# Row maxima of the last batch element in one pass over 128 rows, with keys and queries placed beside the bias by DMA

## The chip, the cores and the metric

The kernel runs on the 8 cores of one Trainium2 chip, every core on its own 4 of the 32 batch elements; the cores exchange nothing. The metric is device time in microseconds (us) of the slowest core.

## The reference, cut to what matters

A token selection, an attention with eight heads, and a mixture of experts. The change touches the attention alone:

```python
h = tok(x)                         # the 187 best of 375 tokens, each times its gate
q, k, v = split(layernorm(h) @ qkv_w.T + qkv_b)          # 8 heads of 8 features
attn = normalised(q) @ normalised(k).T * exp(logit_scale)
attn = softmax(attn + bias[None], axis=-1)  # bias[h, l, m]: an MLP of sign(l-m)*log1p(|l-m|)
h = h + (attn @ v) @ proj_w.T + proj_b
h = h + experts(layernorm(h))      # top 2 of 8 experts, gelu
```

The softmax subtracts each row's maximum of attn + bias. The kernel computes the logits once to get these maxima and once more, transposed and with the maximum folded into the query's row, for the exponentials.

## The kernel before, in words

**Tiling.** The 187 selected tokens of an element stand in two tiles of 94 and 93 (HALF = 94, padded length LQ = 188). Eight heads stand in two groups (g) of four; a head has a quarter (32 partitions, QW) of the 128 partitions. `transpose_heads(b)` (L1231) turns the stacked queries and keys of element b into two PSUM views, `t1_view[0]` (queries) and `t1_view[1]` (keys). ScalarE copies the queries to `qT1` (`queries_turned`, L490). The keys go to `kT`, which has four copies of the columns, one for each head hh of the group, and zeros outside the head's own quarter: DVE copies the quarters of heads 0 and 1 (`transposed_keys`, L835, semaphore `t1_out`, 2 for each element), ScalarE those of heads 2 and 3 (`keys_turned`, L494, semaphore `t1_act`, 2 for each element).

**Row maxima.** `row_max(b, n)` (L1251), n = 0 to 7, does two heads of one tile of 94 rows: one matmul adds the bias (96 rows of `bias_q` against `flip16`, an anti-diagonal of ones; L1266), the second the product of queries and keys (128 rows of `kT`, zeros included; L1268), both over 2 x 187 columns into a half of the PSUM tensor `s1`. DVE takes the maxima (`split_max`, L846). `bias_q` is a sheared read of the distance table `bias_scratch` in device memory. `queries_less_max` (L1271) turns the queries that now carry the negated maximum, `logits(b, u)` (L1281, u = 0 to 7) computes the logits again, with `kT` as the stationary operand, ScalarE takes the exponentials (`exps`, L507), `weigh` (L1301) multiplies by the values.

**Order.** Each engine's program is one list written out by hand; semaphores order it across engines. TensorE's list interleaves the row maxima of element b + 1 with the logits and `weigh` of element b. Around the change it reads (L1500 to L1548): `logits(1, 6)`, `transpose_heads(3)`, `queries_less_max(2, 0)`, `logits(1, 7)`, the row maxima 4 to 7 of element 2 between `logits(2, 0)` to `(2, 2)` and the four `weigh(1, .)`, `queries_less_max(2, 1)`, `logits(2, 3)`; then `row_max(3, 0)`, `row_max(3, 1)`, `outputs_back(1)`, and so on to `row_max(3, 7)`, `queries_less_max(3, 1)`, `logits(3, 3)`, `outputs_back(2)`. DVE's list has `transposed_keys(3, 0)` and `(3, 1)` between `split_max(2, 5)` and `split_max(2, 6)` (L1107), ScalarE's has `keys_turned(3)` between `exps(2, 0)` and `exps(2, 1)` (L631).

**DMA.** SP issues nearly all transfers. Its last load is `w2` (L296); after it SP does nothing until the outputs (L306), which wait for the end of the experts' stage.

Of the kernel before, what the change touches and what calls it, by code (L numbers as in the profile page):

```python
# [40 lines left out]
POOL_TILES = 7  # L41
NEWTON = 3
GATES = 9
MAXTILES = 2 * max(count for _, count in CHUNKS)


# [15 lines left out]
def tiles(c):  # L62

    return 2 * CHUNKS[c][1]


def roots(c):

    return NEWTON if c < 2 else RSQRT


def normed(c):

    return sum(4 * tiles(k) + 3 + roots(k) for k in range(c))


def passed(eng, sem, value):

    if value > 0:
        eng.wait_ge(sem, value)  # L80
# [8 lines left out]
def audio_tower(nc, x, small, weights, row_params, experts, w1_twice, w2_rows, b2_twice, rel_log, out):  # L89
# [7 lines left out]
    with ctx:  # L97
# [6 lines left out]
        def sem(name):  # L104
# [59 lines left out]
        qT1 = sb("qT1", [128, B, 2, LQ], f16)  # L164
        kT = sb("kT", [128, B, 2, 4, LQ], f16)
        qT2 = sb("qT2", [128, 2, LQ], f16)
        V = sb("V", [HALF, B, 2, H, QW])
        P = sb("P", [HALF, 4, 4, LQ])
        oT = sb("oT", [128, 2, LQ])
# [69 lines left out]
            t2_out s2_ready exp_done pv_done oT_out to_ready on_done onT_ready onT_out pr_ready  # L239
            h_done norm_steps xsT_ready xsT_out lg_ready gates0 gates1 gates2 th_done h_ready  # L240
            gelu_done y_ready y_read y_sum y_out y_last out_done half_ready c_small c_weights c_rows
            m2b_scaled t1_act kT_zero low0_done sooner_done low_done b2_done b2_masked y_sums spare""".split()
        S = {n: sem(n) for n in names}
        (c_rel, c_moe, c_moe2, const_pool, const_dve, ones_done, m1c_done, hid_done, dist_ready, dist_rev,
         dist_fwd, dist_low, ls_min, inv_scale, ones_set, ident16_done, rel_ready, sq_done, ln_log,
# [5 lines left out]
         onT_out, pr_ready, h_done, norm_steps, xsT_ready, xsT_out, lg_ready, gates0, gates1, gates2,  # L251
         th_done, h_ready, gelu_done, y_ready, y_read, y_sum, y_out, y_last, out_done, half_ready,
         c_small, c_weights, c_rows, m2b_scaled, t1_act, kT_zero, low0_done, sooner_done, low_done,
         b2_done, b2_masked, y_sums, spare) = [S[n] for n in names]
        gates = (gates0, gates1, gates2)
        x_loaded = [sem("x_loaded%d" % b) for b in range(B)]

# [6 lines left out]
        def _(sp):  # L264
# [28 lines left out]
            sp.dma_start(experts_p[:, :], experts).then_inc(c_moe, 16)  # L293
            sp.dma_start(w1raw[:, :, :].rearrange("p e h -> p (e h)"), w1_twice).then_inc(c_moe, 16)
            sp.dma_start(b2raw[:, :], b2_twice).then_inc(c_moe, 16)
            sp.dma_start(w2[:, :, :].rearrange("p e d -> p (e d)"), w2_rows).then_inc(c_moe2, 16)  # L296

            for m in range(2 * B):
                b, half = m // 2, m % 2
# [80 lines left out]
        def _(act):  # L380
# [247 lines left out]
            queries_turned(3)  # L628

            exps(2, 0)  # L630
            keys_turned(3)  # L631
            exps(2, 1)
            exps(2, 2)
            attention_out(1)
# [38 lines left out]
        def _(dve):  # L673
# [161 lines left out]
            def transposed_keys(b, hh):  # L835


                dve.wait_ge(t1_ready, b + 1)
                if b == 0 and hh == 0:
                    dve.wait_ge(const_dve, 1)  # L840
                if b == 2 and hh == 0:
                    dve.wait_ge(kT_zero, 2)
                q = slice(QW * hh, QW * hh + QW)
                nc.vector.tensor_copy(kT[q, b, :, hh, :], t1_view[1][q, :, :]).then_inc(t1_out, 1)

            def split_max(b, n):  # L846
                if b == B:
# [256 lines left out]
            add_attention(0)  # L1104
            split_max(2, 4)
            split_max(2, 5)
            for hh in range(2):  # L1107
                transposed_keys(3, hh)
            split_max(2, 6)
            split_max(2, 7)  # L1110
            bias_rows()
# [66 lines left out]
        def _(pe):  # L1178
# [40 lines left out]
            def queries_keys_values(b):  # L1219

                if b >= 2:
                    pe.wait_ge(t1_out, 4)
                    pe.wait_ge(t1_act, 4)
                    pe.wait_ge(qT1_out, 2)
                pe.wait_ge(xnT_out, group_of(b) + 1)
                for half in range(2):
                    last = mm(qkv_at[b][0:HALF, half * 3 * C:(half + 1) * 3 * C], xnT[:, b, half * HALF:(half + 1) * HALF],  # L1227
                              w_qkv, start=True, stop=True)
                last.then_inc(qkv_ready, 1)

            def transpose_heads(b):  # L1231

                pe.wait_ge(stack_lo, 2 * b) if b else pe.wait_ge(low0_done, 2)
                pe.wait_ge(stack_hi, 3 * (b + 1))
                pe.wait_ge(sel_out, 3)
                passed(pe, qT1_out, b)
                passed(pe, t1_out, 2 * b)
                passed(pe, t1_act, 2 * b)

                pe.wait_ge(xnT_out, 1)  # L1240
                if b == 2:
                    pe.wait_ge(qkv_out, 4)
                for qk in range(2):
                    for g in range(2):
                        for half in range(2):
                            last = nc.tensor.transpose(t1_view[qk][:, g, half * HALF:(half + 1) * HALF],
                                                       stack[:, b, half, qk, 4 * g:4 * g + 4, :].rearrange("p h w -> p (h w)"),
                                                       ident16[0:HALF, 0:HALF])
                last.then_inc(t1_ready, 1)

            def row_max(b, n):  # L1251
# [6 lines left out]
                    pe.wait_ge(qT1_out, b + 1)  # L1258
                    pe.wait_ge(t1_out, 2 * b + 2)
                if n == 1:  # L1260
                    pe.wait_ge(t1_act, 2 * b + 2)

                passed(pe, neg_max, 8 * b + n - 1)
                o = s1[0:HALF, 512 * (n % 2):512 * (n % 2) + 2 * NSEL]
                shear = HALF * (1 - half)
                mm(o.rearrange("p (h m) -> p h m", h=2), flip16[:, :],  # L1266
                   bias_q[:, 2 * j:2 * j + 2, shear:shear + NSEL], start=True, stop=False)
# [13 lines left out]
            def logits(b, u):  # L1281
# [2 lines left out]
                rows = HALF - tile  # L1284
                if u % 4 == 0:
                    pe.wait_ge(t2_out, 2 * b + g + 1)

                passed(pe, exp_done, 8 * b + u - 1)
                at, h0 = 512 * k, 4 * g + 2 * k
# [257 lines left out]
            logits(b, 4)  # L1547
            normed_outputs(b - 1)  # L1548
            pe.wait_ge(t1_out, 2 * B)
            pe.wait_ge(t1_act, 2 * B)  # L1550
            transpose_normed(0)
            logits(b, 5)
            project(b - 1)
# [5 lines left out]
            pe.wait_ge(low_done, 2)  # L1559
            pe.wait_ge(b2_masked, 2)  # L1560
            pe.wait_ge(t1_out, 2 * B)
            pe.wait_ge(t1_act, 2 * B)
            pe.wait_ge(neg_max, 8 * B)
            route(0)
            logits(b, 7)
# [81 lines left out]
```

## Time and profile before

| | |
|---|---|
| median of 3 runs | 102.87 us (102.59 to 105.76) |
| the profiled execution's own time | 102.79 us |
| its span (slowest core, 3) | 101.1 us (the cores: 100.2 to 101.1 us) |
| granted TensorE clock, mean of each core | 0.990 to 1.000 |
| busy: PE, DVE, ACT, POOL | 90%, 76%, 58%, 22% |

Times are microseconds (us) from the first instruction of the core, unless marked ns. PE is TensorE's matmul, PEld its weight load, DVE is VectorE, ACT ScalarE, POOL GpSimd, SP SyncE; a name with a q (SPq) is an engine's own queue of instructions that issue transfers or wait. L12 is line 12 of the kernel. A matmul's recorded duration contains its way through the array, so consecutive ones overlap. The chain that ended last is followed back from the last instruction, at each step to what released it or to the instruction before it on its engine.

### The profile page before, as it was taken

Reading aid. Unit: us, or ns where it says so; the run is one execution under the profiler, and the core shown is the slowest. Engines: PE = TensorE matmul, PEld = TensorE weight load, DVE = VectorE, ACT = ScalarE, POOL = GpSimd, SP = SyncE. Lnnn points to the kernel's source line nnn. Section 1 sums busy time; section 2 is a strip of 40 time slices with the busy share of each in tenths; the row PEclk is TensorE's granted clock in tenths of the full one; section 3 lists DMA queues with packets and bytes.
Section 4 is the critical chain, followed back from the end, with each engine's and each line's share of the span. In section 5 each row is a group of like instructions: output and inputs, shape, how many; then the busy total and the mean of one; then the engine's idle time right before and its main releaser. Section 6 shows DMA issues by size and latency. Waiting matters only on the chain.

```text
span 101.1 us, 2534 instructions; the slowest of 8 cores (100.2 to 101.1 us)
## 1 busy us (share of the span) xinstructions
PE 90.8 (90%) x903; PEld 68.6 (68%) x903; DVE 76.5 (76%) x271; ACT 58.1 (58%) x152; POOL 22.7 (22%) x61
## 2 busy tenths in 40 slices
PE   0999999898899699999799999997998999999950
PEld 0685499697886377557585588645846988798840
DVE  5849987999899937784657656878696699998481
ACT  2993443165575856766996656357399655547000
POOL 6670030010040000031040000000000036588880
PEclk9999999999999999999999999999999999999998
DMA  2730060698000000000000000000000000000000
GB/s 46 107 65 0 5 183 0 157 196 306 6 3 0 0 0 6 0 0 3 0 0 6 0 0 0 6 0 0 0 0 6 0 3 9 7 13 19 13 9 19
DMA packets 4514, 3.02 MB, mean 30 GB/s; under 512 B 1251, under 2 KB 4243, under 8 KB 4501
## 3 DMA queue, kind: packets, MB, share of 16 engines
q1 hardware_dynamic: 4351, 2.81, 11.1%
q10 hardware_dynamic: 150, 0.04, 0.5%
q8 instruction: 7, 0.11, 0.5%
q14 instruction: 6, 0.05, 0.2%
HBM read 2.65 MB, written 0.21 MB: 28 GB/s over the span
## 4 chain that ended last, share of the span: by engine, by line
PE 65%; DVE 19%; ACT 7%; issue 4%; POOL 1%; POOLq 0%; ACTq 0%; DVEq 0%
PE s L1292 9%; PE s L1395 7%; PE s L1266 5%; PE s L1384 5%; PE MB L1312 5%; PE s L1296 4%; PE s L1268 4%; PE s L1412 3%; PE s L1361 2%; DVE yo L983 2%; PE s L1227 2%; DVE stack L851 2%; PE s L1187 2%; PE MB L1321 1%; PE MB L1384 1%
## 5 line engine op out<-in xcount | busy, mean ns | idle before, releaser
L851 DVE TENSOR_REDUCE stack<-s 94x2 f16<-94x374 f32 x32 | 16.9, 545 | 8.8 <-PE s L1268 8.5
L512 ACT ACTIVATE P<-s 94x376 f32<-94x376 f32 (+1 forms) x32 | 15.4, 480 | 12.7 <-PE s L1296 10.6
L372 POOL TENSOR_TENSOR yw<-yw 94x256 f32<-94x256 f32 (+2 forms) x21 | 10.6, 503 | 32.7 <-DVE yw L968 31.5
L1292 PE MATMUL s<-bias_k,flip 96*94 96x376 f16 (+1 forms) x64 | 15.7, 325 | 0.1
L1395 PE MATMUL s<-ident 128*128 128x128 f16 (+1 forms) x168 | 13.3, 237 | 2.3 <-POOL ident L318 2.3
L1395 PEld LDWEIGHTS s<-ident 128*128 128x128 f16 (+1 forms) x168 | 11.8, 110 | 3.3 <-POOL ident L318 2.3
L545 ACT ACTIVATE hT<-s,experts_p 128x188 f32<-128x188 f32 x32 | 11.1, 423 | 3.7 <-PE s L1361 3.6
L1266 PE MATMUL s<-bias_q,flip 96*94 96x374 f16 x32 | 10.7, 333 | 1.2 <-ACT kT L500 0.6
L1296 PE MATMUL s<-qT,kT 128*94 128x188 f16 (+1 forms) x64 | 10.4, 243 | 0.0
L1268 PE MATMUL s<-kT,qT 128*94 128x374 f16 x32 | 10.3, 323 | 0.0
L1384 PE MATMUL s<-w,hT 128*94 128x64 f32 x96 | 10.0, 249 | 0.0
L1384 PEld LDWEIGHTS s<-w,hT 128*94 128x94 f32 x96 | 8.8, 162 | 1.4 <-issue 1.1
L1296 PEld LDWEIGHTS s<-qT,kT 128*94 128x94 f16 (+1 forms) x64 | 7.8, 122 | 2.4
L1292 PEld LDWEIGHTS s<-bias_k,flip 96*94 96x94 f16 (+1 forms) x64 | 6.7, 124 | 2.6 <-issue 0.6
L351 POOL TENSOR_TENSOR stack<-qn,stack 94x128 f16<-94x128 f32 x6 | 2.4, 423 | 26.6 <-ACT stack L479 26.6
L1361 PE MATMUL s<-xsT,w1s 128*128 128x188 f16 x64 | 7.8, 245 | 0.3 <-ACT hT L545 0.3
L1312 PE MATMUL MB<-P,V 93*32 93x188 f32 (+1 forms) x128 | 8.0, 333 | 0.0
L1266 PEld LDWEIGHTS s<-bias_q,flip 96*94 96x94 f16 x32 | 3.9, 121 | 3.7 <-DVE stack L851 1.4
L1361 PEld LDWEIGHTS s<-xsT,w1s 128*128 128x128 f16 x64 | 5.1, 101 | 1.4 <-ACT hT L545 0.7
L730 DVE SCALAR_TENSOR_TENSOR flags<-s,sc,before 125x375 f16<-125x375 f32 x9 | 5.2, 605 | 0.6 <-PE s L1187 0.6
L1312 PEld LDWEIGHTS MB<-P,V 93*32 93x32 f32 (+1 forms) x128 | 2.7, 108 | 2.6 <-issue 1.0
L968 DVE TENSOR_TENSOR yw<-s,wfull 94x512 f32<-94x512 f32 x5 | 3.4, 682 | 1.2 <-PE s L1384 1.2
(188 smaller groups left out, 169.7 us busy)
## 6 DMA issues: line engine op xcount, KB each, us to landing
bias_k<-bias_scratch SPq DMA_DIRECT2D x2, 423.0 KB, 7.1
w1raw<-w_twice_dram SPq DMA_DIRECT2D x1, 512.0 KB
bias_q<-bias_scratch SPq DMA_DIRECT2D x1, 421.5 KB, 4.5
X<-in_x_dram SPq DMA_DIRECT2D x4, 90.0 KB, 2.9
w<-w_rows_dram SPq DMA_DIRECT2D x1, 256.0 KB, 6.3
out_dram<-yo SPq DMA_DIRECT2D x4, 23.5 KB
out_dram<-yo SPq DMA_DIRECT2D x4, 23.2 KB
w_all<-weights_dram SPq DMA_DIRECT2D x1, 65.0 KB
```

What stands on the lines that cost most here:

```text
L372: nc.gpsimd.tensor_tensor(yw[:, m, 0:half, :], yw[:, m, 0:half, :], yw[:, m, half:2 * half, :], ALU.add).then_inc(y_sum, 1)
L512: nc.scalar.activation(P[0:rows, pair, 2 * k:2 * k + 2, :].rearrange("p j l -> p (j l)"), s2[0:rows, 512 * k:512 * k + 2 * LQ], ACT.Exp, s ...
L545: nc.scalar.activation(hT[:, e, 2 * b:2 * b + 2, :].rearrange("p t l -> p (t l)"), layer1[n % 4][:, 0:LQ], ACT.Gelu, bias=b1c[:, e:e + 1], ...
L851: nc.vector.tensor_reduce(stack[:, b, half, 0, 2 * j:2 * j + 2, 24:25], s1[0:HALF, 512 * (n % 2):512 * (n % 2) + 2 * NSEL].rearrange("p (h ...
L1266: mm(o.rearrange("p (h m) -> p h m", h=2), flip16[:, :], bias_q[:, 2 * j:2 * j + 2, shear:shear + NSEL], start=True, stop=False)
L1268: mm(o.rearrange("p (h m) -> p h m", h=2), qT1[:, b, g, half * HALF:(half + 1) * HALF], kT[:, b, g, hh:hh + 2, 0:NSEL], start=False, stop= ...
L1292: mm(s2[0:rows, at:at + 2 * LQ].rearrange("p (h l) -> p h l", h=2), flip16[:, 0:rows], bias_k[:, part, h0:h0 + 2, shear:shear + LQ], start ...
L1296: last = mm(s2[0:rows, at + j * LQ:at + (j + 1) * LQ], kT[:, b, g, 2 * k + j, tile * HALF:tile * HALF + rows], qT2[:, g, :], start=False, ...
L1312: last = mm(MB[QW * hh:QW * hh + QW, g * LQ:(g + 1) * LQ], V[0:rows, b, tile, 4 * g + hh, :], P[0:rows, u, hh, :], start=tile == 0, stop=t ...
L1361: last = mm(layer1[n % 4][:, 0:LQ], w1s[:, e, part, :], xsT[:, 2 * b:2 * b + 2, :].rearrange("p t l -> p (t l)"), start=part == 0, stop=pa ...
L1384: last = mm(o[:, (e - at) * C:(e - at + 1) * C], hT[:, e, m, :], w2[:, e, :], start=False, stop=True, skip_group_check=True)
L1395: mm(bank[:, 0:128], operand[:, :], operand[:, :], start=True, stop=True)
```

## The change

For element 3 alone (`MERGED = (3,)`), `row_max` no longer adds the bias and the product in two matmuls over 2 x 187 columns. It does two matmuls, one for each head, over 187 columns each, whose 128 rows hold 96 rows of bias and the 32 rows of that head's keys (`row_k`), against 96 rows of the anti-diagonal and the head's 32 rows of queries (`row_q`). Both operands are put together by DMA from SP: 4 transfers of bias and 4 of the anti-diagonal early on, ahead of the load of `w2`; and, when the keys of element 3 are turned, 4 transfers of keys, 4 of queries into the last 32 partitions, then 4 that fill `kT` (which the logits still read). DVE now copies the turned keys once, over 128 partitions, into `turned_k`; ScalarE's `keys_turned(3)` is gone. `row_max(3, 0)` waits for the 16 transfers of the first two kinds, `logits(3, 0)` for the last 4. Waits on `t1_act` count two fewer from element 3 on. The declarations of the three new semaphores are left out here.

```diff
--- before.py
+++ after.py
@@ -41,6 +41,7 @@
 POOL_TILES = 7
 NEWTON = 3
 GATES = 9
+MERGED = (3,)
 MAXTILES = 2 * max(count for _, count in CHUNKS)
 
 
@@ -72,6 +73,11 @@
 def normed(c):
 
     return sum(4 * tiles(k) + 3 + roots(k) for k in range(c))
+
+
+def turned(b):
+
+    return 2 * sum(k not in MERGED for k in range(b + 1))
 
 
 def passed(eng, sem, value):
@@ -164,6 +170,9 @@
         qT1 = sb("qT1", [128, B, 2, LQ], f16)
         kT = sb("kT", [128, B, 2, 4, LQ], f16)
         qT2 = sb("qT2", [128, 2, LQ], f16)
+        turned_k = sb("turned_k", [128, len(MERGED), 2, LQ], f16)
+        row_k = sb("row_k", [128, 4, 2, 2, LQ], f16)
+        row_q = sb("row_q", [128, 4, 2, LQ], f16)
         V = sb("V", [HALF, B, 2, H, QW])
         P = sb("P", [HALF, 4, 4, LQ])
         oT = sb("oT", [128, 2, LQ])
@@ -293,7 +303,32 @@
             sp.dma_start(experts_p[:, :], experts).then_inc(c_moe, 16)
             sp.dma_start(w1raw[:, :, :].rearrange("p e h -> p (e h)"), w1_twice).then_inc(c_moe, 16)
             sp.dma_start(b2raw[:, :], b2_twice).then_inc(c_moe, 16)
+            for half in range(2):
+                for g in range(2):
+                    sp.dma_start(row_k[0:ROWS, :, half, g, 0:NSEL],
+                                 bass.AP(bias_dram.tensor, bias_dram.offset + (2 * H + 4 * g) * RW + 1 + HALF * (1 - half),
+                                         [[1, ROWS], [RW, 4], [1, NSEL]])).then_inc(rows_filled, 16)
+            sp.wait_ge(const_pool, 10)
+            for hh in range(4):
+                sp.dma_start(row_q[0:ROWS, hh, :, :].rearrange("p g (t l) -> p (g t) l", t=2),
+                             flip16[:, :].rearrange("p (o l) -> p o l", o=1).broadcast_to([ROWS, 4, HALF])).then_inc(rows_filled, 16)
             sp.dma_start(w2[:, :, :].rearrange("p e d -> p (e d)"), w2_rows).then_inc(c_moe2, 16)
+
+            for i, b in enumerate(MERGED):
+                quads = [slice(QW * hh, QW * hh + QW) for hh in range(4)]
+                passed(sp, s1_ready, 16 * i)
+                sp.wait_ge(t1_out, 2 * b + 2)
+                for hh in range(4):
+                    sp.dma_start(row_k[ROWS:128, hh, :, :, :].rearrange("p t g l -> p t (g l)"),
+                                 turned_k[quads[hh], i, :, :].rearrange("p (o g) l -> p o (g l)", o=1)
+                                 .broadcast_to([QW, 2, 2 * LQ])).then_inc(rows_placed, 16)
+                sp.wait_ge(qT1_out, b + 1)
+                for hh in range(4):
+                    sp.dma_start(row_q[ROWS:128, hh, :, :], qT1[quads[hh], b, :, :]).then_inc(rows_placed, 16)
+                if b == 3:
+                    sp.wait_ge(kT_zero, 2)
+                for hh in range(4):
+                    sp.dma_start(kT[quads[hh], b, :, hh, :], turned_k[quads[hh], i, :, :]).then_inc(keys_placed, 16)
 
             for m in range(2 * B):
                 b, half = m // 2, m % 2
@@ -628,7 +663,6 @@
             queries_turned(3)
 
             exps(2, 0)
-            keys_turned(3)
             exps(2, 1)
             exps(2, 2)
             attention_out(1)
@@ -842,6 +876,11 @@
                     dve.wait_ge(kT_zero, 2)
                 q = slice(QW * hh, QW * hh + QW)
                 nc.vector.tensor_copy(kT[q, b, :, hh, :], t1_view[1][q, :, :]).then_inc(t1_out, 1)
+
+            def turned_keys(b):
+
+                dve.wait_ge(t1_ready, b + 1)
+                nc.vector.tensor_copy(turned_k[:, MERGED.index(b), :, :], t1_view[1]).then_inc(t1_out, 2)
 
             def split_max(b, n):
                 if b == B:
@@ -1104,8 +1143,7 @@
             add_attention(0)
             split_max(2, 4)
             split_max(2, 5)
-            for hh in range(2):
-                transposed_keys(3, hh)
+            turned_keys(3)
             split_max(2, 6)
             split_max(2, 7)
             bias_rows()
@@ -1220,7 +1258,7 @@
 
                 if b >= 2:
                     pe.wait_ge(t1_out, 4)
-                    pe.wait_ge(t1_act, 4)
+                    pe.wait_ge(t1_act, turned(1))
                     pe.wait_ge(qT1_out, 2)
                 pe.wait_ge(xnT_out, group_of(b) + 1)
                 for half in range(2):
@@ -1235,7 +1273,7 @@
                 pe.wait_ge(sel_out, 3)
                 passed(pe, qT1_out, b)
                 passed(pe, t1_out, 2 * b)
-                passed(pe, t1_act, 2 * b)
+                passed(pe, t1_act, turned(b - 1))
 
                 pe.wait_ge(xnT_out, 1)
                 if b == 2:
@@ -1258,10 +1296,19 @@
                     pe.wait_ge(qT1_out, b + 1)
                     pe.wait_ge(t1_out, 2 * b + 2)
                 if n == 1:
-                    pe.wait_ge(t1_act, 2 * b + 2)
+                    pe.wait_ge(t1_act, turned(b))
+                if n == 0 and b in MERGED:
+                    pe.wait_ge(rows_filled, 16 * 8)
+                    pe.wait_ge(rows_placed, 16 * 8 * (MERGED.index(b) + 1))
 
                 passed(pe, neg_max, 8 * b + n - 1)
                 o = s1[0:HALF, 512 * (n % 2):512 * (n % 2) + 2 * NSEL]
+                if b in MERGED:
+                    for i in range(2):
+                        last = mm(o[:, i * NSEL:(i + 1) * NSEL], row_q[:, hh + i, g, half * HALF:(half + 1) * HALF],
+                                  row_k[:, hh + i, half, g, 0:NSEL], start=True, stop=True)
+                    last.then_inc(s1_ready, 1)
+                    return
                 shear = HALF * (1 - half)
                 mm(o.rearrange("p (h m) -> p h m", h=2), flip16[:, :],
                    bias_q[:, 2 * j:2 * j + 2, shear:shear + NSEL], start=True, stop=False)
@@ -1284,6 +1331,8 @@
                 rows = HALF - tile
                 if u % 4 == 0:
                     pe.wait_ge(t2_out, 2 * b + g + 1)
+                if u == 0 and b in MERGED:
+                    pe.wait_ge(keys_placed, 16 * 4 * (MERGED.index(b) + 1))
 
                 passed(pe, exp_done, 8 * b + u - 1)
                 at, h0 = 512 * k, 4 * g + 2 * k
@@ -1547,7 +1596,7 @@
             logits(b, 4)
             normed_outputs(b - 1)
             pe.wait_ge(t1_out, 2 * B)
-            pe.wait_ge(t1_act, 2 * B)
+            pe.wait_ge(t1_act, turned(B - 1))
             transpose_normed(0)
             logits(b, 5)
             project(b - 1)
@@ -1559,7 +1608,7 @@
             pe.wait_ge(low_done, 2)
             pe.wait_ge(b2_masked, 2)
             pe.wait_ge(t1_out, 2 * B)
-            pe.wait_ge(t1_act, 2 * B)
+            pe.wait_ge(t1_act, turned(B - 1))
             pe.wait_ge(neg_max, 8 * B)
             route(0)
             logits(b, 7)
```

## Rows read from the trace of the kernel before

**Rows 1.** The profile's page: busy time by engine.

```profile
PE 90.8 (90%) x903; PEld 68.6 (68%) x903; DVE 76.5 (76%) x271; ACT 58.1 (58%) x152; POOL 22.7 (22%) x61
```

**Rows 2.** The page: the chain that ended last, share of the span by engine.

```profile
PE 65%; DVE 19%; ACT 7%; issue 4%; POOL 1%; POOLq 0%; ACTq 0%; DVEq 0%
```

**Rows 3.** That chain in order of time, 58 to 74 us: start, us, what.

```profile
58.37 0.32 PE s L1292 x2
58.70 0.16 PE s L1296 x2
58.86 0.16 PE s L1266
59.02 0.16 PE s L1268
...
66.09 0.29 PE s L1266
...
68.74 0.58 PE MB L1321 x4
...
70.16 0.43 DVE xs L913
...
70.72 0.33 PE MA L1345 x4
```

**Rows 4.** Stages of the slowest core: us, busy, PEclk, DMA share, GB/s.

```profile
53.00:58.70 5.70, 5.70 (x62) 3.21 (x61) 3.81 (x8) 3.75 (x10) 0.00 (x0) 1.00 0.01 3
58.70:68.70 10.00, 10.00 (x97) 6.85 (x95) 7.39 (x30) 5.33 (x16) 0.00 (x0) 1.00 0.01 2
```

**Rows 5.** DVE in order of time, from element 3's keys on: start, us, instruction [idle].

```profile
54.51 0.71 DVE L844 COPY kT<-MA 32x376 f16<-32x376 f16 x2
...
63.54 1.00 DVE L851 TENSOR_REDUCE stack<-s 94x2 f16<-94x374 f32 x2 [0.70 <-PE s L1268]
...
66.58 0.55 DVE L851 TENSOR_REDUCE stack<-s 94x2 f16<-94x374 f32 x1 [0.50 <-PE s L1268]
...
69.35 0.25 DVE L859 RECIPROCAL rz<-MB 94x16 f32<-94x16 f32 x1 [0.21 <-PE MB L1321]
```

**Rows 6.** ScalarE in order of time, around element 3's turned queries and keys.

```profile
53.70 0.47 ACT L492 ACTIVATE qT<-s 128x376 f16<-128x376 f16 x1
...
55.39 0.98 ACT L500 ACTIVATE kT<-MA 32x376 f16<-32x376 f16 x2
```

**Rows 7.** DVE's one copy of 128x376 PSUM elements, by its line.

```profile
L1134 DVE COPY xsT<-MA x1: 354/354/354, 71.1 to 71.1; 128x376 f16<-128x376 f16 x1
```

**Rows 8.** TensorE in order of time: element 3's first row maximum.

```profile
58.70 0.33 PE L1266 MATMUL s<-bias_q,flip 96*94 96x374 f16 x1
```

**Rows 9.** SP's transfers on core 5, an unbroken burst: start, us of issue.

```profile
0.82 0.44 SPq L267 DMA_DIRECT2D X<-in_x_dram  x1
...
3.50 0.41 SPq L275 DMA_DIRECT2D rows_p<-row_params_dram  x1
```

**Rows 10.** SP's transfers on core 3, the slowest core.

```profile
2.56 1.20 SPq L267 DMA_DIRECT2D X<-in_x_dram  x1
...
9.59 0.27 SPq L278 DMA_DIRECT2D bias_scratch<-dist  x1
10.95 0.33 SPq L286 DMA_DIRECT2D bias_q<-bias_scratch  x1
...
16.05 0.55 SPq L292 DMA_DIRECT2D bias_k<-bias_scratch  x1
```

**Rows 11.** DMA issues by tile: KB each, median us from issue to landing.

```profile
bias_k<-bias_scratch SPq DMA_DIRECT2D x2, 423.0 KB, 7.1
...
rows_p<-row_params_dram SPq DMA_DIRECT2D x1, 54.0 KB, 2.6
```

**Rows 12.** End of the span: us, busy, PEclk; PE's last work ends before 98.

```profile
97.50:98.50 1.00, 0.04 (x1) 0.00 (x0) 0.89 (x4) 0.00 (x0) 0.73 (x3) 1.00 0.04 9
...
99.50:100.30 0.80, 0.00 (x0) 0.00 (x0) 0.00 (x0) 0.00 (x0) 0.00 (x0) 0.86 0.20 44
```

More of the change, by code:

```diff
@@ L241, in audio_tower @@
             gelu_done y_ready y_read y_sum y_out y_last out_done half_ready c_small c_weights c_rows
-            m2b_scaled t1_act kT_zero low0_done sooner_done low_done b2_done b2_masked y_sums spare""".split()
+            m2b_scaled t1_act kT_zero low0_done sooner_done low_done b2_done b2_masked y_sums
+            rows_filled rows_placed keys_placed spare""".split()
         S = {n: sem(n) for n in names}
@@ L253, in audio_tower @@
          c_small, c_weights, c_rows, m2b_scaled, t1_act, kT_zero, low0_done, sooner_done, low_done,
-         b2_done, b2_masked, y_sums, spare) = [S[n] for n in names]
+         b2_done, b2_masked, y_sums, rows_filled, rows_placed, keys_placed, spare) = [S[n] for n in names]
         gates = (gates0, gates1, gates2)
```

## The prediction, made before the changed kernel ran

> **What bounds the kernel now.** I read the profile in the order page, chain, stages, single engines. The page gives TensorE 90% busy, DVE 76%, ScalarE 58% [rows 1], and the chain that ended last lies for 65% of the span on TensorE, 19% on DVE and 7% on ScalarE [rows 2]. Shares over the whole span do not price an edit in one stage, so next comes the chain in order of time. From 58.37 to the end of L1321 at 69.32 it runs from one TensorE entry to the next without a gap, nothing else on it [rows 3]. The table of stages says the same: 10.00 of the 10.00 us between 58.7 and 68.7 are TensorE work, at the full clock (1.00, the 2.4 GHz level), and the DMA engines stand at a share of 0.01 [rows 4]. DVE is busy for 7.39 of those 10 us and ScalarE for 5.33. So a microsecond less of TensorE's work here is a microsecond less in the span, as long as neither DVE nor a new wait steps in. All eight row maxima of element 3 lie in this stretch.
>
> **What the change removes on TensorE.** A row maximum is now two matmuls over 374 columns each. In the chain each (L1266, L1268) costs 0.16 us [rows 3]. The new pair has 187 columns each. The nearest row is the pair of L1296, two matmuls over 188 columns with a weight load of their own each, as the new ones have: together 0.16 us [rows 3]. So a row maximum falls from 0.32 to 0.16 us, and eight of them save 8 x 0.162 = 1.30 us. The 128 rows that the new ones use cost no more than 96: L1268, with 128 rows, takes the 0.16 us of L1266, with 96. Where a row maximum follows `weigh`, its first matmul takes 0.29 instead of 0.16 us [rows 3]; these 0.13 us belong to the change of operand type and stay. Bounds of this term: if the two weight loads did not overlap, nothing would be saved (0); if all overlapped, 1.30. The pair of L1296 is the same form, so I take 1.30.
>
> **Does DVE let it through?** DVE waits for the row maxima of element 3 three times late in the stretch: 0.70 us ahead of `split_max(3, 4)`, 0.50 ahead of `split_max(3, 7)`, then 0.21 ahead of `divide` [rows 5]. With TensorE earlier by five row maxima (0.81 us) at the first of these, by all eight (1.30) at the second and third, DVE moves 0.81 and then, its 0.50 us of idle time gone, 1.31 earlier. That is all of TensorE's gain, just. ScalarE's exponentials wait for TensorE and move with it. Behind it `xs` of DVE (70.16) and the transposes of TensorE (70.72) follow [rows 3], and all that comes later is the same work, so it moves rigidly.
>
> **What it removes and moves on DVE and ScalarE.** Two copies of 32x376, 0.71 us in all at 54.51, become one of 128x376, whose price is 0.354 us [rows 5, 7]. ScalarE loses 0.98 us at 55.39 [rows 6]. Both I cost at nothing: TensorE is the chain there (5.70 of 5.70 us [rows 4]) and the next `split_max` and `exps` wait for it. If that cover were gone, they would be worth 0.36 and 0.98 us.
>
> **What it adds: the early transfers.** Four of bias (96x4 runs of 374 B) and four of the anti-diagonal (96x4 runs of 188 B), 3,072 packets in all, stand behind `b2raw` and ahead of `w2`. The two loads of `bias_k`, half as many (2 x 96x8 runs), are issued about 16.05 [rows 10] and land 7.1 us (median) after their issue [rows 11], near 24. Twice that again puts the end of the new eight near 38 to 40 us, against 58.7 where they are first needed: hidden by some 19 us. `w2` is needed only in the experts' stage. The constant that they wait for, `flip16`, is among POOL's first instructions, and SP's queue holds nothing behind them but `w2` and the outputs. Cost 0; without that cover it would be the whole overrun at `row_max(3, 0)`.
>
> **What it adds: the transfers on the path.** This is the term that decides. `row_max(3, 0)` now needs eight transfers that can't start before the keys are turned. Before, its first matmul starts at 58.70 [rows 8]; the DVE copy starts at 54.51 [rows 5]. The lead is 4.19 us.
> - Copy: 54.51 + 0.35 = 54.86, SP awake about 54.91. The queries (ScalarE, 53.70 + 0.47 = 54.17) are there by then [rows 6].
> - Eight issues, one behind the other. In an unbroken burst on core 5 the first starts at 0.82 and the seventh at 3.50: 2.68 us for six spacings, 0.447 each [rows 9]. Seven spacings are 3.13 us, so the eighth starts at 58.04.
> - Landing. No row shows a transfer from SBUF to SBUF. The nearest are one from SBUF to device memory: issued at 9.59, the SP instruction that waits for it starts at 10.95, 1.36 us [rows 10], and one in a burst from device memory to SBUF: 2.6 us [rows 11]. The new ones are small (48 KB or less, 64 runs), so nearer to the first; I take 1.5 us: landed at 59.54.
> - Wake: DVE's `xs` ends at 70.59 and the transposes start at 70.72 [rows 3], 0.13 us: the first matmul starts at 59.67, 0.97 us after 58.70.
>
> Bounds. Short end: an issue of 0.33 us (L286 [rows 10]) plus 0.05 between two, 7 x 0.38 = 2.66, and 1.36 to land: 54.91 + 2.66 + 1.36 + 0.13 = 59.06, a stall of 0.36. Should each cost 0.27 + 0.05 (L278 [rows 10]), the stall is 0 (58.64). Long end: 0.55 + 0.04 for each, as `bias_k` [rows 10], 4.13 us, and 2.6 to land: 61.77, a stall of 3.1.
>
> What queues behind the waiting matmul is all of TensorE's list: `row_max(3, 1)`, `outputs_back(1)`, `logits(2, 4)`, and so DVE's maxima and ScalarE's exponentials. None of it can be done meanwhile.
>
> The last four transfers (into `kT`) start at 58.04 + 4 x 0.447 = 59.8 at the latest and land at 61.3; `logits(3, 0)` stands behind `row_max(3, 5)`, whose maximum DVE takes up at 63.54 [rows 5] and which, with a stall of 0.97 and six row maxima faster, still comes near 63.5. Hidden by 2 us.
>
> **The sum.** -1.30 + 0.97 = -0.33 us on the profiled execution's 102.79: 102.46. The median of the runs shown is 0.08 us above that execution, which gives 102.5.
>
> The 1.5 us for landing can be set against a rule. DMA: Bandwidth & Descriptors, section on the anatomy of one DMA, in the Trainium skill has about 2.0 us of fixed cost for each transfer on GpSimd's path, whatever its size, most of it the receipt from the target memory and heaviest for device memory. With 2.0 us in place of 1.5 the sum is +0.17, a kernel that gains nothing: by that rule a step on the path through a DMA is a bad trade for 1.3 us of matmuls.
>
> **The rivals.**
> - A: *the transfers land in time, the whole 1.30 us comes back*: 101.6 us. For it: an isolated issue takes only 0.27 to 0.33 us [rows 10], and short rows may land fast. Against it: the burst of [rows 9] needs 0.447 for each on the average of six.
> - B: *the gain is eaten exactly or a bit more*: landing at 2.0 us or later, the stall 1.3 to 2.2 us, time 102.9 to 103.8. For it: landings in a burst took 2.6 us [rows 11]. Against it: those come from device memory with more bytes.
> - C: *slower*: SP's burst is interrupted. On core 3 one issue of its burst took 1.20 us [rows 10] in place of some 0.43 (0.44 and 0.41 on core 5 [rows 9]). With the long end's spacing and landing, 3.1 us, and 0.77 for such an interruption, the stall is 3.9, the net +2.6, 105.5 us. Slower than before starts where the stall passes 1.30 us, over 2% where it passes 3.4. The slowest of eight cores counts, so one interrupted core is enough for the 0.77: that alone, on my forecast's stall, gives +0.44, 103.3 us.
> - D: *the clock falls*. TensorE stands for a microsecond in a stretch where it never stood. At the end of the span it stops before 98 and the clock is still 1.00 to 99.5, then falls (0.86 over 99.5 to 100.3) [rows 12]; a stall below 1.5 us should not do it. One near 3 might, and it would then come on top of C.
> - E: *it does not do what it says*: the new pair is held by its weight loads and saves nothing: 102.9 + 0.97 = 103.8. Against it stands the pair of L1296 [rows 3].
>
> **How the numbers follow.** Forecast (a stall of 0.4 to 1.3 us, 101.9 to 102.9): 0.50. A: 0.14. B, with the interrupted core: 0.25. C with D: 0.06. E: 0.05. The likeliest gives 102.5. Eight in ten: from A's 101.6 down to 101.5 for noise, up through B to 103.8. A run of this kernel tells about 2% (2.1 us) from no change: faster than 100.8 would need more than the 1.30 us that the change can save, 0.02; slower than 104.9 is C, 0.06; the rest, 0.92, is within it.
>
> **What the changed kernel's profile would show.** Right: L1266 and L1268 have 24 entries each, the new line's matmuls have 16 of 128x187, and the chain gives each pair 0.16 us; a gap on TensorE of about 1 us ahead of the first of them, released by a DMA into `row_k` or `row_q`; twelve SP issues from about 54.9, 0.45 us apart; the first matmul of element 3 near 59.7 and the distance from `outputs_back(2)` to the end unchanged. Wrong: no gap (A); a gap beyond 1.3 us (B, C); a second gap at `logits(3, 0)`; PEclk below 1.00 after the gap (D); the new pair at 0.32 us (E); or DVE without idle time from 63 to 70 and TensorE waiting for it, which would mean that DVE does not let the gain through.

## The result: slower, and the profile after

The changed kernel takes 105.94 us (median of 10 runs, 105.56 to 106.27) against 102.69 us for the kernel before on the same chips: a ratio of 1.032, 95% interval 1.0301 to 1.0339. It is 3.25 us slower, where the forecast was 0.3 us faster. (Now and then a run takes some 3 us more, whatever the kernel, mostly with one core that much longer than the others; such runs are left out of all ratios and of the runs that are named one by one.)

The page of the changed kernel (its slowest core is core 4, the profiled execution's own time 106.02 us):

```profile
span 104.3 us, 2552 instructions; the slowest of 8 cores (103.0 to 104.3 us)
...
PE 91.5 (88%) x903; PEld 69.9 (67%) x903; DVE 76.0 (73%) x270; ACT 57.2 (55%) x150; POOL 22.8 (22%) x61
...
PE   1999998997998799997999279999798999999960
...
PEclk9999999999999999999999855899999999999998
...
PE 53%; DVE 23%; ACT 7%; issue 7%; SPq 4%; DMA 2%; POOL 1%; POOLq 0%; ACTq 0%; DVEq 0%
...
L1308 PE MATMUL s<-row_k,row_q 128*94 128x187 f16 x16 | 3.1, 308 | 2.6 <-DMA row_q<-qT 2.6
```

Against [rows 1, 2]: TensorE has become busier by 0.7 us, although the row maxima of element 3 stream half the columns. The chain now has 4% on SP's queue and 2% on a DMA, where it had none. And PEclk, which stood at 9 in every slice up to the last, shows 8, 5, 5, 8 in the middle. The stages tell where (core 4; the columns are those of [rows 4]):

```profile
53.00:57.90 4.90, 4.90 (x54) 2.47 (x52) 3.17 (x7) 2.21 (x6) 0.00 (x0) 1.00 0.21 44
57.90:60.40 2.50, 0.06 (x1) 0.00 (x0) 0.00 (x0) 0.63 (x2) 0.00 (x0) 0.80 0.13 36
60.40:62.00 1.60, 1.46 (x8) 1.45 (x9) 0.55 (x1) 0.00 (x0) 0.00 (x0) 0.50 0.22 44
62.00:66.20 4.20, 4.20 (x23) 3.52 (x22) 2.10 (x5) 1.28 (x4) 0.00 (x0) 0.50 0.03 6
66.20:72.00 5.80, 5.80 (x68) 3.59 (x68) 4.85 (x24) 3.43 (x10) 0.00 (x0) 1.00 0.01 3
```

TensorE stands from 57.9 until 60.54, and then does 5.7 us of work at half the clock (0.50, the 1.2 GHz level) before the full clock is back. The chain in order of time shows what it stood for:

```profile
53.98 0.62 SPq L322
54.60 0.04 issue
54.64 0.61 SPq L322
...
58.43 0.04 issue
58.47 1.82 DMA row_q<-qT
60.30 0.25 issue
60.54 0.83 PE s L1308 x4
61.37 0.85 PE MB L1370 x4
...
67.04 0.32 PE s L1308 x4
```

SP issues the eight transfers from 53.98, one each 0.64 us; the eighth starts at 58.47 and lands 1.82 us later; 0.25 us on, TensorE begins. The last line is the same group of four matmuls as at 60.54, once the clock is back: 0.32 us for two row maxima, the 0.16 for one that was predicted.

From these rows and the timelines of two cores the difference adds up. Core 4: DVE's copy of the keys, the first row maximum, the transposes of `queries_less_max(3, 0)` (L1323); then the same three on core 5:

```profile
53.61 0.34 DVE L883 COPY turned_k<-MA 128x376 f16<-128x376 f16 x1
60.54 0.83 PE L1308 MATMUL s<-row_k,row_q 128*94 128x187 f16 x4 [2.58 <-DMA row_q<-qT]
66.31 0.25 PE L1323 MATMUL s<-ident,stack 94*128 94x94 f16 x2
```

```profile
54.43 0.34 DVE L883 COPY turned_k<-MA 128x376 f16<-128x376 f16 x1
61.32 0.55 PE L1308 MATMUL s<-row_k,row_q 128*94 128x187 f16 x4 [2.54 <-DMA row_q<-qT]
66.04 0.25 PE L1323 MATMUL s<-ident,stack 94*128 94x94 f16 x2
```

In the kernel before, the first row maximum comes 4.19 us after the start of that copy [rows 5, 8]. On core 4 this one was due at 53.61 + 4.19 = 57.80, and it comes at 60.54: a stall of 2.74 us; on core 5 the stall is 2.70. The stretch from there to L1323 takes 5.77 us on core 4 and 4.72 on core 5, where 3.06 us are its length at full clock (in e2 below): the clock costs 2.71 us on core 4 and 1.66 on core 5. Core 5 does this work some 0.8 us later than core 4 and ends at 104.1: the 101.1 of the slowest core before, plus 2.70 of stall, plus 1.66 of clock, less 1.30 saved, is 104.2.

### The profile page after: what moved, and what is told of

The parts are those of the page before. It is cut to its first block, busy times and chain, and to the rows that moved or that the text cites. A ratio compares the mean times of both kernels' runs of the same rounds, so it can differ in the third digit from the quotient of the medians.

```text
span 104.3 us, 2552 instructions; the slowest of 8 cores (103.0 to 104.3 us)
## 1 busy us (share of the span) xinstructions
PE 91.5 (88%) x903; PEld 69.9 (67%) x903; DVE 76.0 (73%) x270; ACT 57.2 (55%) x150; POOL 22.8 (22%) x61
## 4 chain that ended last, share of the span: by engine, by line
PE 53%; DVE 23%; ACT 7%; issue 7%; SPq 4%; DMA 2%; POOL 1%; POOLq 0%; ACTq 0%; DVEq 0%
PE s L1341 8%; PE s L1444 6%; PE s L1433 5%; PE s L1345 4%; PE s L1313 3%; DVE stack L890 3%; PE MB L1361 3%; PE s L1315 2%; PE s L1410 2%; SPq L322 2%; PE s L1308 2%; DVE yo L1022 2%; PE s L1265 2%; PE MB L1370 2%; DVE flags L764 2%
## 5 line engine op out<-in xcount | busy, mean ns | idle before, releaser
L1341 PE MATMUL s<-bias_k,flip 96*94 96x376 f16 (+1 forms) x64 | 16.7, 344 | 0.1
L1345 PE MATMUL s<-qT,kT 128*94 128x188 f16 (+1 forms) x64 | 11.0, 254 | 0.0
L1345 PEld LDWEIGHTS s<-qT,kT 128*94 128x94 f16 (+1 forms) x64 | 8.3, 130 | 2.9
L1313 PE MATMUL s<-bias_q,flip 96*94 96x374 f16 x24 | 8.0, 333 | 1.2 <-ACT kT L535 0.6
L1315 PE MATMUL s<-kT,qT 128*94 128x374 f16 x24 | 7.7, 323 | 0.0
L1308 PE MATMUL s<-row_k,row_q 128*94 128x187 f16 x16 | 3.1, 308 | 2.6 <-DMA row_q<-qT 2.6
L1313 PEld LDWEIGHTS s<-bias_q,flip 96*94 96x94 f16 x24 | 2.9, 121 | 3.0 <-DVE stack L890 1.2
L771 DVE TENSOR_SCALAR onehot<-place,rank,gate 125x188 f32<-125x188 f32 x12 | 4.6, 416 | 0.0
```

What stands on the lines that cost most here:

```text
L1313: mm(o.rearrange("p (h m) -> p h m", h=2), flip16[:, :], bias_q[:, 2 * j:2 * j + 2, shear:shear + NSEL], start=True, stop=False)
L1315: mm(o.rearrange("p (h m) -> p h m", h=2), qT1[:, b, g, half * HALF:(half + 1) * HALF], kT[:, b, g, hh:hh + 2, 0:NSEL], start=False, stop= ...
L1341: mm(s2[0:rows, at:at + 2 * LQ].rearrange("p (h l) -> p h l", h=2), flip16[:, 0:rows], bias_k[:, part, h0:h0 + 2, shear:shear + LQ], start ...
L1345: last = mm(s2[0:rows, at + j * LQ:at + (j + 1) * LQ], kT[:, b, g, 2 * k + j, tile * HALF:tile * HALF + rows], qT2[:, g, :], start=False, ...
```

## The experiments

Two theories stood after this: a stall behind SP's serial issues and a clock that falls because of it (A), or a cost in the other edits, the early transfers among them, or in waits behind the stall (B).

### e1: TensorE kept busy through the stall

```diff
+            pe.wait_ge(t1_out, 2 * B)
+            keep_awake(44, bank=MA)
             row_max(3, 0)
```

> The changed kernel with 44 idle matmuls of 128x128 (into the bank MA, which nothing else uses then) ahead of row_max(3, 0), so that TensorE is busy while the transfers land; nothing else differs. Theory: the loss of 3.25 us is a stall of some 2.5 us, less the 1.30 us saved, plus about 2.05 us that the fallen clock costs. Then the clock stays at 1.00 through 57 to 70 us, the first L1308 matmul still waits for the DMA until about 60.5, and the time is 105.9 - 2.05 = 103.9 us. Rival: the clock is not the cause and the waits behind the stall are; then 105.9 stays.

Measured: ratio 1.0129 (1.0063 to 1.0195), from two runs, of 103.64 and 104.31 us, about the 103.9 forecast. The stages of its slowest core:

```profile
58.10:60.80 2.70, 2.62 (x46) 2.47 (x45) 0.00 (x0) 0.73 (x3) 0.00 (x0) 1.00 0.16 42
60.80:66.00 5.20, 5.19 (x54) 4.34 (x55) 3.96 (x11) 2.40 (x7) 0.00 (x0) 1.00 0.09 18
```

TensorE is busy with idle matmuls until the row maxima begin, still some 2.7 us late, the clock is 1.00, and some 1.6 to 2.3 us of the 3.25 are gone. That part was the clock's.

### e10: kept busy for half of it

The same with `keep_awake(22, bank=MA)`.

> e1 with 22 idle matmuls instead of 44, so that TensorE stands for about 1.3 us instead of 2.5 ahead of the row maxima of element 3. The stall as such is the same; what differs is how long the engine stands in it. Theory: it is the length of the standstill that brings the clock down; e4 had one of 1.08 us with the clock at 1.00, so about 1.3 us should mostly pass: 103.7 to 104.3 us, the clock at 1.00 in most cores. Rival: any standstill of over 1 us in this stretch does it, then 105.9 as in the changed kernel.

Measured: ratio 1.0153 (1.0124 to 1.0182), 104.19 us. Its slowest core, and how long TensorE stood:

```profile
59.00:61.40 2.40, 1.04 (x20) 0.90 (x17) 0.00 (x0) 0.39 (x1) 0.00 (x0) 1.00 0.15 37
61.40:66.00 4.60, 4.60 (x48) 4.04 (x52) 3.37 (x9) 2.35 (x6) 0.00 (x0) 1.00 0.10 21
```

```profile
PE s L1308 <- DMA row_q<-qT: 1.4, 1, 1.4
```

Half the idle matmuls kept the clock as well as all of them: it is 1.00 through this stretch in all eight cores. The difference from the changed kernel, 1.75 us, is the clock's price with the stall left as it is.

### e2: the rows placed early

The rows hold the keys and queries of element 1, so that nothing waits; the row maxima of element 3 are then those of other rows.

```diff
-                sp.wait_ge(t1_out, 2 * b + 2)
+                sp.wait_ge(qT1_out, b - 1)
+                sp.wait_ge(t1_out, 2 * b - 2)
+                sp.wait_ge(t1_act, 2 * b - 2)
...
-                                 turned_k[quads[hh], i, :, :].rearrange("p (o g) l -> p o (g l)", o=1)
-                                 .broadcast_to([QW, 2, 2 * LQ])).then_inc(rows_placed, 16)
+                        sp.dma_start(row_k[ROWS:128, hh, t, :, :], kT[quads[hh], b - 2, :, hh, :]).then_inc(rows_placed, 16)
...
-                    sp.dma_start(row_q[ROWS:128, hh, :, :], qT1[quads[hh], b, :, :]).then_inc(rows_placed, 16)
+                    sp.dma_start(row_q[ROWS:128, hh, :, :], qT1[quads[hh], b - 2, :, :]).then_inc(rows_placed, 16)
+                sp.wait_ge(t1_out, 2 * b + 2)
```

> The changed kernel with the keys and queries of element 1 in the last 32 rows instead of those of element 3, so that SP can place them some 20 us earlier (from kT and qT1, 12 transfers); the row maxima of element 3 are therefore those of other rows and the output of element 3 is only near. The transfers of the keys into kT stay where they are. Nothing waits on the path then. Theory: the merged matmuls save 1.30 us and everything else that was added is hidden: 102.7 - 1.3 = 101.4 us, clock 1.00. Rival: the early transfers or the other edits cost something themselves, or DVE holds the gain back: 102 to 103 us.

Measured: ratio 0.988 (0.9852 to 0.9908), 101.48 us against 102.83: 1.2 to 1.3 us less, the forecast's 1.30. TensorE in order of time around the first merged matmuls:

```profile
58.24 0.33 PE L1346 MATMUL s<-qT,kT 128*93 128x188 f16 x2
58.40 0.48 PE L1309 MATMUL s<-row_k,row_q 128*94 128x187 f16 x4
58.72 0.60 PE L1371 MATMUL MB<-ident,oT 128*94 128x128 f32 x4
...
61.46 0.26 PE L1324 MATMUL s<-ident,stack 94*128 94x94 f16 x2
```

No gap, four merged matmuls in 0.32 us, and 3.06 us from the first of them to the transposes (58.40 to 61.46). So the saving is real, and what else the change adds costs at most some 0.35 us (by the upper end of the interval 0.95 us are saved, against the 1.30 of the merged matmuls). The three steps are then -1.3 us (e2), +2.7 for the stall (e10 less e2) and +1.75 for the clock (the changed kernel less e10). That they come to the whole 3.2 us proves nothing, as they are differences of the same four times. What they can be checked against lies outside them: the first is, within its interval, the 1.30 of the forecast, the second is the stall of 2.74 us that the trace shows, and the third lies in the 1.66 to 2.71 that the slow stretch costs there.

### e3: the early transfers alone

The kernel before with the transfers of bias and anti-diagonal into `row_k` and `row_q`, which nobody reads.

> The kernel before with only the eight early transfers (bias and anti-diagonal into row_k and row_q) ahead of w2, which nobody reads. Theory: hidden, 102.7 us, no difference. Rival: they slow the stage between 20 and 28 us, where they run, by contention: 0.3 to 1 us more.

Measured: ratio 0.9997 (0.9981 to 1.0013), no difference. With e2, which holds all the other edits, nothing measurable is left of B.

### e4: the queries issued by ScalarE

```diff
             queries_turned(3)
+            act.wait_ge(qT1_out, B)
+            for hh in range(4):
+                act.dma_start(row_q[ROWS:128, hh, :, :],
+                              qT1[QW * hh:QW * hh + QW, 3, :, :]).then_inc(rows_placed, 16)
```

(and the four are gone from SP's list)

> The changed kernel with the four transfers of queries issued by ScalarE right behind its copy of the queries instead of by SP. Theory: the loss comes from eight issues one behind the other, 0.64 us each. With four on SP, issued 53.98 to 56.5 on the slowest core, the last lands at about 55.9 + 1.8 = 57.7, before the 57.96 at which TensorE comes; the four on ScalarE occupy it from about 53.3 to 55.9 and delay exps(2, 0) by some 2 us. Stall 0 to 0.5 us, clock 1.00, time 101.5 to 102.3 us. Rival: the transfers' landing sets the time, not the issue (two queues share the same engines): still a stall over 1.5 us and 105 us; or ScalarE's delay comes in its place, 103 us or more.

Measured: ratio 0.9944 (0.9924 to 0.9965), 102.11 us: the stall at the row maxima is gone and the loss with it, so it was the number of issues in one queue: the same eight transfers, four on each of two queues, land in time. A new wait takes part of the gain. ScalarE in order of time, and TensorE's waits, on core 2:

```profile
54.04 3.35 ACTq L663 DMA_DIRECT2D row_q<-qT  x4
57.50 0.85 ACT L544 ACTIVATE P<-s 94x376 f32<-94x376 f32 x2 [3.48 <-PE MB L1362]
```

```profile
PE s L1342 <- ACT P L544: 1.1, 1, 1.1
```

Four issues hold ScalarE for 3.35 us, `exps(2, 0)` comes late, and `logits(2, 2)` waits for it, 1.1 us on this core and 0.6 or less on others.

### e7: what an issue costs

The kernel before, with transfers of 752 B runs in the time in which SP is idle, each alone and waited for, then bursts of five:

```diff
+            sp.dma_start(pb[96:128, 0, :], probe_src[0:32, :]).then_inc(rows_placed, 16)
+            sp.wait_ge(rows_placed, 16)
...
+            sp.dma_start(pb[96:98, 5, :], probe_src[0:2, :]).then_inc(rows_placed, 16)
...
+            sp.dma_start(pb[96:128, 6, :], bass.AP(bias_dram.tensor, bias_dram.offset, [[1, 32], [1, 2 * LQ]])).then_inc(rows_placed, 16)
+            sp.wait_ge(rows_placed, 96)
+            sp.dma_start(probe_dram[:, 0:2 * LQ], probe_src[0:32, :]).then_inc(rows_placed, 16)
```

> The kernel before, with transfers of 752 B runs into scratch issued by SP in the time in which it is idle: seven alone, each waited for (32 partitions from SBUF to SBUF, the same with two runs each, 96, 8 and 2 partitions, 32 from device memory, 32 to device memory), then bursts of five (SBUF to SBUF, from device memory, to device memory). Theory: what makes an issue take 0.6 us is SBUF on both sides, for any size: about 0.6 us and 1.8 us to landing for the first five, 0.3 us for the two with device memory. Rival: it is the burst; then the single ones take 0.3 us and only bursts 0.6. Second rival: it goes by the number of partitions.

SP in order of time (start, length of the issue). In this order: from SBUF to SBUF 32 partitions, 32 with two runs each, 96, 8 and 2 partitions; 32 from device memory; 32 to device memory; then the bursts.

```profile
34.11 0.60 SPq L305 DMA_DIRECT2D pb<-probe_src  x1
35.97 0.67 SPq L307 DMA_DIRECT2D pb<-probe_src  x1
38.04 0.59 SPq L309 DMA_DIRECT2D pb<-probe_src  x1
41.58 0.71 SPq L311 DMA_DIRECT2D pb<-probe_src  x1
43.48 0.60 SPq L313 DMA_DIRECT2D pb<-probe_src  x1
45.10 0.34 SPq L315 DMA_DIRECT2D pb<-bias_scratch  x1
47.04 0.32 SPq L317 DMA_DIRECT2D probe_scratch<-probe_src  x1
48.52 3.01 SPq L320 DMA_DIRECT2D pb<-probe_src  x5
52.79 2.90 SPq L323 DMA_DIRECT2D pb<-bias_scratch  x5
58.62 2.15 SPq L326 DMA_DIRECT2D probe_scratch<-probe_src  x5
```

A single issue with SBUF on both sides takes 0.59 to 0.71 us, whether it moves 2 partitions or 96; with device memory on one side it takes 0.32 to 0.34. From one issue to the next that waited for it is 1.86 us for 32 partitions from SBUF to SBUF (34.11 to 35.97), 1.62 for 2 partitions, 1.48 for 32 to device memory.

In a burst of five, one costs 0.60 us from SBUF to SBUF (3.01 for the five) and 0.43 to device memory (2.15). From device memory the five took 2.90 us: four of them 0.31 to 0.42 each and the last 1.16 (1.11 to 1.54 on three other cores), and what held that one is not shown.

The theory holds for single issues: 0.6 against 0.33 us. The second rival falls between 2 and 96 partitions of one run each. The first falls for SBUF on both sides, but a burst does add about 0.1 us to each issue with device memory on one side, so there the two kinds are 0.60 and 0.43 us apart, not twofold. More runs are another matter: the four transfers of the anti-diagonal in the changed kernel (SBUF on both sides, 96x4 runs) took 0.63 to 2.13 us each to issue. Why SBUF on both sides costs more is not shown.

### e5 and e6: the merged form only where the list leaves time

Both keep the copies of `kT` as before. Group 1 (row maxima 4 to 7) of element 3 (e5), of elements 1 and 3 (e6); DVE copies the group's keys once more, for SP.

```diff
+                if b in MERGED and g == 1:
+                    if n == 4:
+                        pe.wait_ge(rows_filled, 16 * 3)
+                        pe.wait_ge(rows_placed, 16 * 8 * (MERGED.index(b) + 1))
...
+                if hh == 0 and b in MERGED:
+                    nc.vector.tensor_copy(turned_k[:, MERGED.index(b), :], t1_view[1][:, 1, :]).then_inc(keys_placed, 1)
```

> The kernel before, with the merged matmuls only where the list leaves time for the transfers: group 1 of element 3 (the row maxima 4 to 7). The quarters of kT are copied by DVE and ScalarE as before; DVE copies in addition the 188 columns of group 1's keys of all heads (0.25 us), and SP places 4 transfers of queries and 4 of keys. Theory: the keys are there at about 54.8 on the slowest core, the eighth transfer is issued some 4.5 us later and lands at about 61.3; row_max(3, 4) comes at 62.95. No stall, half of the saving: 102.8 - 0.65 = 102.15 us, clock 1.00. Rival: the extra DVE copy or a late landing eats it: 102.8 or more.

> The same for group 1 of elements 1 and 3. Element 1's keys are turned at about 34, its row_max(1, 4) comes near 43, so the eight transfers are hidden there too. Theory: another 0.65 us where TensorE sets the pace (42 to 46.6): 102.8 - 1.3 = 101.5 us. Rival: in element 1's stretch ScalarE or DVE takes the pace over (the chain goes over ScalarE from 46.6 on), and only part of the 0.65 comes back: 101.6 to 102.1 us.

Measured: e5 101.90 and 101.98 us in two runs, half of the saving or a bit more; two are too few for an interval. e6 0.9954 (0.9921 to 0.9987), with runs in two groups, 101.58 and 101.65, and 102.44 to 102.58 us. The slowest core, core 1, of the profiled one of 102.46:

```profile
30.00:35.50 5.50, 4.20 (x32) 2.91 (x31) 4.34 (x16) 3.71 (x10) 0.00 (x0) 1.00 0.07 15
35.50:39.00 3.50, 3.50 (x16) 2.64 (x14) 1.77 (x4) 1.42 (x3) 0.00 (x0) 0.51 0.11 21
39.00:44.00 5.00, 4.94 (x47) 3.41 (x46) 3.17 (x9) 3.29 (x11) 0.00 (x0) 1.00 0.01 3
```

The clock fell here too, where TensorE waits for DVE:

```profile
PE s L1314 <- DVE stack L880: 0.8, 1, 0.8
```

That wait was the second of two close together: the engine stood 0.35 us until 32.78, worked for some 1.0 us, and stood 0.81 us. All eight cores of this run had both waits, and the clock fell in core 1 alone; the other seven stayed at 1.00. In the kernel before and in e8 the two are 0.35 and 0.65 us.

### e8: the same without the extra copy, and e9: element 2 as well

SP takes the keys straight out of `kT`, the queries first. e9 adds the row maxima 4, 6 and 7 of element 2, and a second set of rows.

```diff
-MERGED = (1, 3)
+MERGED = {1: (4, 5, 6, 7), 3: (4, 5, 6, 7)}
...
-                    sp.dma_start(row_k[ROWS:128, hh, :, :],
-                                 turned_k[quads[hh], i, :].rearrange("p (o l) -> p o l", o=1)
-                                 .broadcast_to([QW, 2, LQ])).then_inc(rows_placed, 16)
...
+                    if pair:
+                        sp.wait_ge(t1_act, 2 * b + 2)
+                    else:
+                        sp.wait_ge(t1_out, 2 * b + 2)
+                    for hh in hs:
+                        sp.dma_start(row_k[ROWS:128, r, hh, :, :],
+                                     kT[QW * hh:QW * hh + QW, b, 1, hh, :].rearrange("p (o l) -> p o l", o=1)
+                                     .broadcast_to([QW, 2, LQ])).then_inc((keys_placed, rows_placed)[pair], 16)
```

> Group 1 of elements 1 and 3 merged as in e6, but without the extra DVE copy: SP takes the keys straight from the quarters that DVE and ScalarE write into kT, queries first. The programs of DVE and ScalarE are those of the kernel before. Theory: e6 lost part of its gain to the clock, which fell in some cores behind a TensorE gap near 34 us that the extra copy had stretched from 0.65 to 0.81 us. Without the copy the gap is 0.65 again, no core falls to 0.98, and all runs come to 101.5 us (2 x 4 row maxima at 0.162 us). Rival: the merged matmuls of element 1 themselves bring the clock down or are not on the path: 102.1 to 102.5 as in e6.

> e8 and the row maxima 4, 6 and 7 of element 2 as well, with a second set of rows. Row maximum (2, 4) needs the first four transfers (queries and keys of heads 0 and 1) some 4.9 us after the queries are turned, (2, 6) the other four some 6.6 us after. Theory: eleven row maxima x 0.162 = 1.78 us less, 101.0 us. Rival: at (2, 4) or (2, 6) TensorE waits for a transfer (issue 0.64 each, 1.9 us to landing), some tenths of a us, and the gain is that of e8 or less.

Measured: e8 0.9883 (0.9863 to 0.9904), runs of 101.39 to 101.53 us, all in one group. In e8 that wait of TensorE near 34 us is back at 0.65 us, and no core's clock fell there in the profiled run. e9 0.9847 (0.9817 to 0.9876), runs of 100.88 to 101.43 us. Four runs make up its ratio, and their median is the 101.0 of the forecast. TensorE does wait for a transfer, as the rival had it, but only for 0.2 us, as the last line of its waits says:

```profile
PE s L1307 <- DMA row_k<-kT: 0.2, 1, 0.2
```

Both beat both kernels, by less than 2%; whether e9 beats e8 their intervals leave open. One more run of e9, left out of its ratio, took 102.77 us: its core 7 took 101.0 us at a mean clock of 0.982, close to what the cores of e6 whose clock fell have (100.6 to 100.8 us, 0.981 or 0.982). No trace of that run was kept, so whether e9 is free of the fall is open.

## Why the prediction was wrong, by its own steps

- **What bounds the kernel, the saving, DVE's part**: right. The new pair costs 0.16 us, the eight save 1.2 to 1.3 us where nothing waits (e2), DVE lets it through. Rival E falls; A's 101.6 us is what e2 takes (101.48), once nothing waits.
- **Copies on DVE and ScalarE, the early transfers, the transfers into `kT`**: right that they are hidden (e3, e2). The last of the early ones was issued at 23.0 us and took at most 7.0 to land, so they were there by 30, not near 38.
- **The transfers on the path: the step that failed, by the size of its terms.** The lead was 4.19 us as read. The seven spacings were put at 3.13 us and took 4.49 (53.98 to 58.47); the landing at 1.50 and took 1.82; the wake at 0.13 and took 0.25. That makes 1.8 us and turns the stall of 0.97 into one of 2.7. The spacing, by far the largest miss, came from the burst of [rows 9], whose transfers all have device memory on one side; e7 shows that in a burst an issue costs 0.60 us with SBUF on both sides and 0.43 to device memory. The prediction noted for the landing that no row shows a transfer from SBUF to SBUF, but did not ask it for the spacing; a burst was the right likeness, the memories at its ends were not. The long end named for the stall, 3.1 us with 0.59 for each issue, did hold it; the range did not reach there, because the likely value was taken from the other kind.
- **Rival D, the clock: dismissed from the wrong row.** The end of the span [rows 12] was read as saying that a stall under 1.5 us leaves the clock alone and one near 3 might not, and the sum had nothing for it. That was a single stop of TensorE. In the changed kernel the clock fell in all eight cores. On core 4 it fell some 1.5 us after the engine stopped (0.80 over the 2.50 us from 57.9 on means half the clock for the last 1.0); on core 5 only some 1.1 us after the engine had begun again at 61.32:

```profile
61.10:62.38 1.28, 1.06 (x10) 1.00 (x11) 0.59 (x2) 0.00 (x0) 0.00 (x0) 1.00 0.18 38
62.38:65.80 3.42, 3.42 (x20) 2.87 (x18) 2.07 (x5) 1.17 (x3) 0.00 (x0) 0.50 0.07 14
```

  In e6 it fell in one core behind waits of 0.35 and 0.81 us, while e4 with 1.1 and e10 with 1.4 us kept it. The rows of the kernel before could not tell which stall would do it, so the rival should have stood with every stall longer than the ones that TensorE already had once it was at work (0.66 us at most), at 1.7 to 2.7 us (e10, and the two cores above), and so with B, not only with C. That term alone moves the result from 1.5% slower (e10) to 3.2%.
- **Rival C** gave the right sign from the wrong mechanism: no issue was interrupted on the path, all eight were slow. That its 105.5 us lies near the measured 105.94 is luck, as it has a stall of 3.9 us and no clock in it.
- **The rule that was set against the sum.** The transfers into `row_k` and `row_q` landed 1.8 to 2.0 us after their issue. By DMA: Bandwidth & Descriptors, section on the anatomy of one DMA, in the Trainium skill the fixed cost is about 2.0 us on GpSimd's path; SP's transfers in this trace come near it. By that rule the sum would have been 0.5 us higher, and so nearer, but the 1.4 us of slow issues and the clock it would not have changed.

## What to carry to other kernels

A chain of small transfers in front of the bounding engine costs, from the first issue on, one spacing for each issue but the last (0.64 us each here, with SBUF on both sides) plus 1.8 us for the last to land and 0.25 us to wake: 6.6 us for the eight. So count the issues first, and take the price of an issue from one with the same memories at its ends. Where TensorE would stand longer than it does anywhere in the kernel before, add what a fallen clock costs, or keep it busy. The saving itself was sound: used only where the list of work leaves the transfers some 5 us or more (e8, e9), the same matmuls make the kernel 1.2 to 1.5% faster than the kernel before.

## What was not expected of the hardware

- A single issue from SBUF to SBUF takes 0.59 to 0.71 us on SP, for 2 partitions as for 96; with device memory on one side it is 0.32 to 0.34 us alone (e7) and about 0.43 in a burst to device memory. Four from SBUF to SBUF hold ScalarE for 3.35 us (e4).
- The clock's fall does not go by the length of one standstill alone: 2.6 us brought it down in all cores, 1.4 (e10) and 1.1 (e4) did not, and in e6 waits of 0.35 and 0.81 us close together did in one core of eight.
- The price differs between cores for the same standstill: on core 4 the clock was at half for 5.7 us of TensorE's work, on core 5 for 3.4 us. Core 4 reached the row maxima 0.8 us ahead of core 5 and still ended 0.2 us behind it, at 104.3 us.
